# Attention probabilities stored as packed rows instead of padded key blocks, with one signal per head

**Trace summary.** How to read it: one execution, slowest core, us unless ns; L and a number is a source line. 1 busy time by engine, 2 the same in 40 slices (tenths; PEclk the granted TensorE clock), 3 DMA queues, 4 the chain that set the end, 5 groups by cost and what they waited for, 6 DMA issues and landing times.

```text
span 2097.4 us, 37509 instructions
## 1 busy us (share of the span) xinstructions
PE 2058.9 (98%) x11780; PEld 1539.2 (73%) x11780; DVE 946.0 (45%) x3719; ACT 823.7 (39%) x2122; POOL 840.8 (40%) x958
## 2 busy tenths in 40 slices
PE   9999999999999999999999999999999999999998
PEld 5555666566656656666667666899999999999956
DVE  3536556565574574566546523222222222222236
ACT  5746646645556475466564112111111111111110
POOL 3436527437356276275274604122222223222332
PEclk9999999999999999999999999999999999999999
DMA  6800002100100000000003201477888788778841
GB/s 206 254 1 11 11 22 77 45 15 22 36 20 13 32 16 4 33 20 19 12 17 129 98 11 44 158 259 264 269 267 265 263 270 266 260 263 260 279 113 60
DMA packets 101731, 245.69 MB, mean 117 GB/s; under 512 B 22412, under 2 KB 78187, under 8 KB 93240
## 3 DMA queue, kind: packets, MB, share of 16 engines
q1 hardware_dynamic: 75448, 224.09, 29.6%
q0 software_dynamic: 26112, 19.55, 5.8%
HBM read 193.97 MB, written 87.91 MB: 134 GB/s over the span
## 4 chain that ended last, share of the span: by engine, by line
PE 92%; DVE 3%; ACT 3%; issue 2%; POOL 0%; DVEq 0%; ACTq 0%; POOLq 0%
PE bank L1934 20%; PE bank L1543 10%; PE bank L1947 10%; PE bank L1589 8%; PE bank L1579 7%; PE bank L1554 7%; PE bank L1841 6%; PE bank L1565 5%; PE bank L1534 5%; PE bank L1853 4%; ACT pT L788 2%; PE bank L1626 1%; PE bank L1634 1%; PE bank L1602 1%; PE bank L1642 1%
## 5 line engine op out<-in xcount | busy, mean ns | idle before, releaser
L681 POOL TENSOR_TENSOR prob<-prob,rsum 128x512 f32<-128x512 f32 (+3 forms) x512 | 350.1, 715 | 486.5 <-DVE rsum L1091 486.3
L1934 PE MATMUL bank<-pT,big_w 128*128 128x160 f32 x3072 | 438.2, 299 | 0.0
L1934 PEld LDWEIGHTS bank<-pT,big_w 128*128 128x128 f32 x3072 | 422.7, 190 | 0.1
L804 ACT ACTIVATE prob<-prob,negmax 128x512 f32<-128x512 f32 (+3 forms) x512 | 284.5, 564 | 216.8 <-DVE negmax L1082 216.8
L687 POOL DMA_INDIRECT disp<-send,slot x288 | 283.1, 983 | 189.9 <-DVE slot L1268 102.6
L733 POOL DMA_INDIRECT acc<-qk,token_e x64 | 99.1, 1548 | 488.2 <-ACT qk L964 185.3
L1082 DVE CUSTOM_DVE_ANT_0 prob<-bank,bias 128x512 f32<-128x512 f32 (+3 forms) x512 | 220.8, 487 | 155.6 <-PE bank L1554 145.1
L957 ACT ACTIVATE pT<-bank 128x480 f32<-128x480 f32 x128 | 73.0, 570 | 458.8 <-PE bank L1934 458.8
L1543 PE MATMUL bank<-xT,big_w 128*128 128x512 f32 x512 | 245.3, 602 | 2.6 <-ACT v_s L788 1.7
L1406 DVE TENSOR_TENSOR pT<-pT,bank 128x480 f32<-128x480 f32 x128 | 83.8, 654 | 335.9 <-PE bank L1934 335.8
L1947 PE MATMUL bank<-pT,big_w 128*128 128x160 f32 x1536 | 219.3, 300 | 0.0
(11 more groups left out here) (195 smaller groups left out, 2378.9 us busy)
## 6 DMA issues: line engine op xcount, KB each, us to landing
big_w<-ew SPq DMA_DIRECT2D x64, 1536.0 KB, 7.0
big_w<-ew SPq DMA_DIRECT2D x64, 768.0 KB, 5.5
disp<-send SPq DMA_DIRECT2D x1, 10272.0 KB, 39.6
xT<-disp SPq DMA_DIRECT2D x64, 160.5 KB, 5.3
disp<-send,slot POOLq DMA_INDIRECT x288
x<-x SPq DMA_DIRECT2D x8, 512.0 KB, 3.9
x_d<-x SPq DMA_DIRECT2D x8, 512.0 KB, 2.7
hT_d<-hT SPq DMA_DIRECT2D x8, 512.0 KB, 2.6
```

The costliest lines, as they stand in the source:

```text
L681: i = g.tensor_tensor(pr, pr, rsum[:, n, j:T].rearrange("p (t a) -> p t a", a=1).to_broadcast([P, T - j, P]), ALU.mult)
L804: a.activation(prob_rows(n, t), prob_rows(n, t), ACT.Exp, bias=negmax[:, n, t:t + 1], scale=-1.0, accum_out=psumm[:, n, t:t + 1]).then_inc ...
L1934: i = mm(bank[2 * half + 1 - part][:, q * CAP:(q + 1) * CAP], w1[:, c, f * P:(f + 1) * P], xbT[:, c], start=(c == 0), stop=(c == C - 1), s ...
```

**Timings so far.**

| | us |
|---|---|
| median of three runs | 2099.48 |
| the profiled execution, its own time | 2099.48 |
| its span in the profile | 2097.4 |
| TensorE matmul busy | 2058.9 (98%) |
| TensorE weight load busy | 1539.2 (73%) |
| VectorE / ScalarE / GpSimd busy | 946.0 (45%) / 823.7 (39%) / 840.8 (40%) |
| GpSimd's 512 products of `prob` (L681) | 350.1, of 715 ns each |
| TensorE busy in 400 to 1100 us | 685.02 of 700 |
| TensorE busy in 1260 to 2000 us | 738.55 of 740 |
| TensorE busy in 2000 to 2098 us | 89.85 of 98 |
| load of 1536 KB of expert weights, issue to landing | 7.0 |

**Computes.**

```python
x = x + _layernorm(_L0_attn_ref(_layernorm(x)))   # causal softmax attention, 16 heads of 64
x = x + _layernorm(_L0_ffn_ref(_layernorm(x)))    # linear map 256 -> 256
x = x + _layernorm(_L1_attn_ref(_layernorm(x)))   # linear attention through 16x16 states
x = x + _layernorm(_L1_ffn_ref(_layernorm(x)))    # top 8 of 64 experts, and a shared expert

# the softmax that the change is about, per sequence and head:
scores = einsum('bihd,bjhd->bhij', q, k) * scale + slope * (pos_i - pos_j)
scores = where(pos_i >= pos_j, scores, -1e30)
attn = softmax(scores, axis=-1)
out = einsum('bhij,bjhd->bihd', attn, v)
```

**Change tried.**

`prob` becomes `[P, 4, 1280]`: each head's four row tiles lie one behind the other (row 3 at column 0, row 2 at 512, row 0 at 896, row 1 at 1024). The bias, exponential and product of a row tile each act on one contiguous run. GpSimd multiplies by row tile instead of by key block, still four instructions per head, and signals once behind the fourth instead of three times; TensorE waits for that signal before a head's first transposes, where it used to wait before each of the three units. The shared expert's weights, in the smaller tile, are loaded as 2560 columns first and the rest (512 and 1536 columns) after a later transpose than before, and TensorE waits for the rest before the third hidden unit. At the very end VectorE scales and stores the first three tiles before the second gate of the last tile, not behind it.

```diff
-        prob = sb("prob", [P, 2 * 2, T, N])
+        prob = sb("prob", [P, 2 * 2, 10 * P])
-        def prob_rows(n, t):
-            return prob[:, n % 4, 0:t + 1, t * P:(t + 1) * P]
+        P_AT = {3: 0, 2: 512, 0: 896, 1: 1024}
-        SW_MID = 2 * T * N
+        SW_HEAD = 2 * 10 * P
# SyncE
-            sp.dma_start(sw_s[:, 0:W1C], sw[:, 0:W1C]).then_inc(sw_head, 16)
-            sp.dma_start(sw_s[:, W1C:SW_MID], sw[:, W1C:SW_MID]).then_inc(sw_rest, 16)
-            sp.wait_ge(ring_psum, ring_count(last, ("T", 0, 0, 2)))
-            sp.dma_start(sw_s[:, SW_MID:EWC], sw[:, SW_MID:EWC]).then_inc(sw_rest, 16)
+            sp.dma_start(sw_s[:, 0:SW_HEAD], sw[:, 0:SW_HEAD]).then_inc(sw_head, 16)
+            sp.wait_ge(ring_psum, ring_count(last, ("T", 0, 1, 2)))
+            for a, z in ((SW_HEAD, W1C), (W1C, EWC)):
+                sp.dma_start(sw_s[:, a:z], sw[:, a:z]).then_inc(sw_rest, 16)
# GpSimd
-                for unit in T_UNITS:
-                    for j, _ in unit:
-                        pr = prob[:, n % 4, j, j * P:N].rearrange("p (t n) -> p t n", n=P)
-                        i = g.tensor_tensor(pr, pr, rsum[:, n, j:T].rearrange("p (t a) -> p t a", a=1).to_broadcast(
-                            [P, T - j, P]), ALU.mult)
-                    i.then_inc(probs, 1)
+                for t in range(T):
+                    pr = prob[:, n % 4, P_AT[t]:P_AT[t] + COLS[t]]
+                    i = g.tensor_tensor(pr, pr, rsum[:, n, t:t + 1].to_broadcast([P, COLS[t]]), ALU.mult)
+                i.then_inc(probs, 1)
# ScalarE
-                    a.activation(prob_rows(n, t), prob_rows(n, t), ACT.Exp, bias=negmax[:, n, t:t + 1],
+                    at_t = slice(P_AT[t], P_AT[t] + COLS[t])
+                    a.activation(prob[:, n % 4, at_t], prob[:, n % 4, at_t], ACT.Exp, bias=negmax[:, n, t:t + 1],
# VectorE
-                            out=prob_rows(n, t), in0=blocks_of(bank[score_banks(hp, u)[s]][:, col:col + COLS[t]]),
-                            in1=blocks_of(bias[:, N - COLS[t]:N]),
+                            out=prob[:, n % 4, P_AT[t]:P_AT[t] + COLS[t]],
+                            in0=bank[score_banks(hp, u)[s]][:, col:col + COLS[t]], in1=bias[:, N - COLS[t]:N],
# VectorE, the end
             def scaled_last(tiles):
+                roots(tiles)
                 scaled(B - 1, tiles)
             sums(B - 1, PIECES[0])
             tile_gate(0)
-            roots(PIECES[0])
+            scaled_last(PIECES[0])
             tile_gate(1)
-            scaled_last(PIECES[0])
             sums(B - 1, PIECES[1])
-            roots(PIECES[1])
             scaled_last(PIECES[1])
# TensorE
-                pe.wait_ge(probs, at(i, H * len(T_UNITS), n * len(T_UNITS) + u + 1))
+                if u == 0:
+                    pe.wait_ge(probs, at(i, H, n + 1))
-                                                  prob[:, n % 4, j, t * P:(t + 1) * P], ident[:])
+                                                  prob[:, n % 4, P_AT[t] + j * P:P_AT[t] + (j + 1) * P], ident[:])
+                    if i == 0 and f == 2:
+                        pe.wait_ge(sw_rest, 32)
                         if i:
                             pe.wait_ge(early_ready, 2 * i)
-                        else:
-                            pe.wait_ge(sw_rest, 32)
```

More of the change, by code:

```diff
@@ L200, in chunks @@
             return x_[:].rearrange("p t d -> p (t d)").rearrange("p (c n) -> p c n", c=C)
-        sw_s = prob[:].rearrange("p a j n -> p (a j n)")[:, 0:EWC]
+        sw_s = prob[:].rearrange("p a n -> p (a n)")[:, 0:EWC]
         hT_early = [xT[:], chunks(xa), chunks(xs), oT[:, FC:HP], chunks(x1)]
@@ L428, in bass_sandwich @@
         S_UNITS = [[(3, 0)], [(2, 0), (0, 3 * P)], [(1, 0)]]
-        def prob_rows(n, t):
-            return prob[:, n % 4, 0:t + 1, t * P:(t + 1) * P]
-        def blocks_of(row):
-            return row.rearrange("p (j n) -> p j n", n=P)
+        P_AT = {3: 0, 2: 512, 0: 896, 1: 1024}
         T_UNITS = [[(0, 0)], [(1, 0), (3, 384)], [(2, 0)]]
```

**Predicted.** TensorE was taken to bound the stage where the change acts, busy 685 of 700 us. First pair 1.4, sequence ends 0.7 and kernel end 1.0 summed to 3.1 us more, 2102.6 us, range 2100.6 to 2104.6.

**After the run.** New time over old: 1.009, so slower.

The changed kernel takes 2119.18 us (median of four, 2118.79 to 2120.85) against 2100.12 us of the kernel before (median of four): 19.06 us more, a ratio of 1.009 with a 95% interval of 1.0078 to 1.0102. The profiled execution took 2118.96 us, with a span of 2116.9 us.

The account below looks back on a forecast made before the run.

Parts of the forecast that it names:

- The step that failed: Ordinary steps of a sequence: a head's products are done before its transposes begin, so no time was counted for them.
- The first sequence: First pair: transposes, starting at 33.37 us, must wait for all four products until 35.00; about 1.4 us more after part returns.
- The step at the end of a sequence: Products done at 702.94 us, transposes start at 702.92: about 0.1 us for each of seven sequences, 0.7 us together.
- The end of the kernel: Scaling and addition ahead of VectorE's second gate delay it about 1.4 us; the last sums come about 1.0 us later.
- The later load of the shared weights: Shared weights, loaded later, still land some microseconds before their first use.
- That packed rows cost nothing in themselves: Bias, exponential and product on packed rows take what they took; elements and instruction counts stay the same.
- The forecast of the slower side: Row products a fifth slower on GpSimd: each sequence's last step waits about 0.6 us more, near 2107 us; chance of slower 0.23.

**Why the kernel became 19 us slower, and the prediction missed it.**

The forecast was 2102.6 us, no change, with a range up to 2104.6. It was wrong: 2119.18 us. Point by point:

- **The cause.** TensorE now waits for all four products of a head before the first transposes, in place of one. That wait alone, put into the old kernel with everything else left, took 18.8 us (2118.02 against 2099.22 us), with the same 25 waits (18.9 us; 19.9 us in the changed kernel) in the same steps. TensorE is the engine that bounds this stage, so most of what it waits there comes out of the end.
- **The step that failed** was the sentence that in the ordinary steps the products are done before the transposes begin, which put their cost at nothing. A sequence has eight steps, and they are not alike. In the fifth sequence of the kernel before, the first head's transposes began 2.30, 2.51, 4.83, 1.48, 7.15, 6.27, 5.60 and 2.71 us behind the start of its products. In the changed kernel a head's products take 2.75 us and the transposes begin 0.12 us behind them, at 2.87 us. So four of the eight steps came too early, the first, second, fourth and eighth, and the forecast had counted only the eighth. The second step in the kernel before (transposes 2.5 us behind the start of the products; the fourth is shown under the result):

```profile
601.14 5.47 POOL L681 TENSOR_TENSOR prob<-prob,rsum 128x512 f32<-128x512 f32 x8 [7.44 <-DVE rsum L1091]
...
603.66 0.66 PE L1565 MATMUL bank<-ident,prob 128*128 128x128 f32 x4
```

  These four steps lost 0.12, 0.44, 1.21 and 0.16 us in the changed kernel, 1.9 us in all (the first step lost little for its distance, since the wait of 0.25 us for `v_s` behind it is gone). Six such sequences are 11.3 us, the last 1.4. In the second and fourth step TensorE has no other matmuls between the scores and the transposes; in the four steps that lost nothing it has.
- **The first sequence**, forecast at 1.4 us in its first pair, lost 6.1: 1.0 before the pair, where the projection's weights landed later (which came and went between runs of like kernels, and is no effect of the change), 2.9 in the pair, and 2.3 in three further steps (the third, fifth and seventh, where the transposes had come 2.19, 1.60 and 2.19 us behind the start of the products). Of the 2.9 in the pair, 1.3 are the wait (2.21 us against 0.50 and 0.38), near the forecast 1.4. The rest, for which the forecast had no term, is that the next eight instructions ran at a granted TensorE clock of 0.55 to 0.60: 1.01 and 3.25 us in place of 0.66 and 1.88. In an execution with the same wait on first heads alone, the clock stayed at 1.00 there and the pair lost 1.2 us.
- **The step at the end of a sequence**, forecast at 0.1 us for each of seven sequences, was 0.16 in six and nothing in the first and the last: 0.9 us for the forecast 0.7. Right.
- **The end of the kernel**, forecast at 1.0 us because the scaling (1.06) and addition (0.96) now come before VectorE's second gate (its last product ahead of TensorE's last six matmuls), lost 1.05 us: the gate began at 2108.50, and the six matmuls waited 0.77 us for it. Right.
- **The later load of the shared weights**, forecast to land in time, did: TensorE has no wait for it, and its delay did not grow between the attention's end (18.7 us) and the last tile (18.45).
- **That packed rows cost nothing in themselves** was right for the instructions on the rows. The products kept 716 ns each (715), the exponentials 564. With six products per head the padded tile took 2106.29 us and the packed one 2107.32, and the 1.0 us between them is the end's. But multiplying by row was not quite free: VectorE was busy 6.1 us longer, 4.8 of it in small instructions beside the products, and the products of the second step began about 0.2 us later than in the old layout with the same wait, some 1.2 us in six sequences. This is in the traces; no run isolates it.
- **The forecast of the slower side** named products slower by a fifth on GpSimd, 0.6 us more in each sequence's last step and near 2107 us. The products did not become slower. The path is steeper than was feared, and in another place: six products in place of four made a pair's products a tenth longer (6.05 us in place of 5.47) and cost 6.3 us in the old kernel, about 0.6 to 0.7 of it in the fourth step of each sequence and nothing in the last.
- **Which head.** The wait on the first head alone took 17.0 us, on the second alone 11.5, both 18.8. Each head is met by TensorE early in its products; who waits at the first arrives late enough at the second.

Sum: 1.0 (start) + 5.1 (rest of the first sequence) + 11.3 + 1.4 + 1.05 (end) - 0.3 (won back between) = 19.5 us, the difference of the two spans (2116.9 - 2097.4). Of it, 1.0 (the start) is luck of the two profiled executions, and the 1.65 to 1.7 us of the lower clock need not come in every one.

**What to carry to other kernels.**

Before a signal is made coarser, take the time from the producer's start to the consumer's first use in every kind of step of a loop, not in one: here it was 1.5 to 7.2 us in the eight steps of one loop, and only the four below 2.87 us (the whole group's 2.75 us and 0.12 us to the consumer's start) paid. A change of layout that forces an order of work (rows first) costs through what the consumer can start on, even when none of the instructions that it touches is dearer. And where two waits of one consumer follow each other, removing either alone wins less than its own length, so price them together.

**What the runs showed of the hardware.**

- GpSimd's float32 product with a broadcast factor took 397, 608, 821 and 1036 ns for 128, 256, 384 and 512 columns in the packed tile, and 396, 605, 823 and 1035 ns in the padded one: 1.66 ns a column and 0.18 us besides, whether one factor serves the whole run (packed) or each 128 columns have their own (padded).
- VectorE's small normalisation instructions (four columns, 0.16 us alone) took up to 1.05 us beside GpSimd's products. Of the 61 in the changed kernel that took over 0.25 us, 55 ended within 0.06 us of the end of a product, as one at 605.56 us, 0.03 us behind a product's end. VectorE was busy 944.2 to 946.0 us in the four kernels with four products per head by key block, 949.2 and 949.7 us in the two with six, and 951.6 and 952.1 us in two with four by row. That GpSimd's running product holds VectorE up fits all of this; no run isolates it.
- TensorE's granted clock fell behind short idle times, but not behind each: after 2.21 us in two kernels (0.50 in 36.2 to 39.5 us of the changed one), not after 2.22 us at the same place in a third, and in that third after 1.74 us at another place (0.50 in 450 to 452 us), where 1.60 us in a like kernel had no effect. Each fall cost about 1.7 us (4.77 us of matmuls in place of 3.12, 4.26 in place of 2.54). 0.5 is the lower of its two levels, 1.2 GHz, and 1.00 the upper, 2.4 GHz. The length of the idle time alone does not decide; what else does is open. The Trainium skill (TensorE: Matmul & The Clock Gate, What's actually happening) says that the gate's recorded events show these two levels only. The trace agrees: the 0.55 and 0.60 are means over 2 us each, in part at 1.00, and the stretch between reads 0.50.
